# Gate product, transpose of X, expert biases and table loads reordered in the feed phases of an eight-core transformer kernel

### What is the reference?

```python
x = x + attention(layer_norm(x), layer_norm(x))
x = x + attention(layer_norm(x), context)
# feed part, by layer
# 0 (GEGLU):  lin, g = split(h @ Wff1 + b1); y = (lin * (g * sigmoid(1.702 * g))) @ Wff2 + b2
# 1 (MoE):    top 2 of 8 experts by logits h @ rw.T; y = sum gate_e * (gelu(h @ fc1_e.T + b) @ fc2_e.T + b2_e)
# 2 (FFN):    y = relu(h @ w1.T + b1) @ w2.T + b2
# 3 (FFN):    y = gelu(h @ w1 + b1) @ w2 + b2
x = x + y          # h = layer_norm(x), hidden width 512
```

### Which lines change?

In the GEGLU phase the gate product of item n + 1 is issued in step n, ahead of the transpose of `new`, and the twelve fillers of the projection are left out there. In the expert phase VectorE adds the expert biases at the step's start; TensorE transposes `new` at expert 3 and projects it at expert 5 (before: 2 and 4), while V's projection stays at 2; ScalarE's copies move accordingly. In the last attention step before layers 0, 1 and 3's feed phases a one-column activation with the phase's function is issued on ScalarE.

```diff
--- before.py
+++ after.py
@@ -722,8 +722,6 @@
             def routes(n, early):
 
                 if early:
-                    if kind_is(item(n), "moe"):
-                        add_expert_biases(item(n))
                     if kind_is(item(n + 3), "moe"):
                         coefficients(item(n + 3))
                 else:
@@ -807,6 +805,8 @@
                     nc.vector.tensor_copy(MASK[:, 0, :], tile("causal")).then_inc(sem["consts_copied"], 1)
                     nc.vector.tensor_copy(MASK[:, 1, :], tile("causalT")).then_inc(sem["consts_copied"], 1)
 
+                if kind_is(cur, "moe"):
+                    add_expert_biases(cur)
                 split = nxt if nxt and nxt.att else None
                 together = old is not None and old.att or kind_is(old, "ffn")
                 copied = False
@@ -951,6 +951,11 @@
 
                 nc.scalar.activation(TABLE[:, :], NHALF[:, :], ACT.Exp).then_inc(sem["table_set"], 1)
 
+            def feed_table(it):
+
+                func = ACT.Gelu_apprx_sigmoid if it.kind == "geglu" else ACT.Gelu
+                nc.scalar.activation(TABLE[:, :], NHALF[:, :], func).then_inc(sem["table_set"], 1)
+
             def mid_parts(it):
                 p = it.n % 2
                 wait(act, *all_to("qk_resid", it.n))
@@ -1017,7 +1022,7 @@
                 if kind_is(cur, "geglu", "ffn") and nxt and nxt.att:
                     exps_table()
                 if kind_is(cur, "moe"):
-                    for e in range(3):
+                    for e in range(4):
                         hidden(cur, e)
                 if kind_is(item(n + 3), "guide"):
                     act.wait_ge(sem["mask_psum"], 1)
@@ -1025,14 +1030,17 @@
                 if new:
                     turned(new)
                 if kind_is(cur, "moe"):
-                    for e in range(3, 5):
-                        hidden(cur, e)
-                if new and new.att:
+                    hidden(cur, 4)
+                if new and new.att and not kind_is(cur, "moe"):
                     first_parts(new)
-                    if not kind_is(cur, "moe"):
-                        mid_parts(new)
+                    mid_parts(new)
+                if cur and cur.att and nxt and nxt.feed and nxt.layer != 2:
+                    feed_table(nxt)
                 if kind_is(cur, "moe"):
-                    for e in range(5, E):
+                    hidden(cur, 5)
+                    if new and new.att:
+                        first_parts(new)
+                    for e in range(6, E):
                         hidden(cur, e)
                     if not kind_is(nxt, "moe"):
                         exps_table()
@@ -1232,6 +1240,13 @@
 
                 wait(pe, *all_to("hid_done", it.n - 2))
                 fc1(it, T_BANK[it.n % 2], 0, "fc1_psum")
+
+            def start_geglu(it):
+                start_feed(it)
+
+                wait(pe, *all_to("gate_done", it.n - 1))
+                wait(pe, *all_to("hid_done", it.n - 2))
+                fc1(it, T_BANK[0], F, "gate_psum")
 
             def logits(it):
                 wait(pe, *all_to("xT_ready", it.n))
@@ -1386,11 +1401,8 @@
                         project_out(cur)
                     routes(n)
                     continue
-                if kind_is(cur, "geglu"):
-                    start_feed(cur)
-
-                    wait(pe, *all_to("hid_done", n - 1))
-                    fc1(cur, T_BANK[0], F, "gate_psum")
+                if kind_is(cur, "geglu") and not kind_is(old, "geglu"):
+                    start_geglu(cur)
                 elif kind_is(cur, "ffn") and not kind_is(old, "ffn"):
                     start_ffn(cur)
                 elif kind_is(cur, "moe"):
@@ -1406,11 +1418,12 @@
                             if nxt and nxt.att:
                                 turn_maxima(nxt)
                         if e == 2:
+                            project_v(prev)
+                        if e == 3:
                             if kind_is(item(n + 3), "guide"):
                                 block_router(n)
-                            project_v(prev)
                             turn_x(new)
-                        if e == 4:
+                        if e == 5:
                             project(new)
                     routes(n)
                 if not kind_is(cur, "moe"):
@@ -1418,6 +1431,7 @@
                     if kind_is(cur, "ffn") and kind_is(nxt, "ffn"):
                         start_ffn(nxt)
                     if kind_is(cur, "geglu"):
+                        wait(pe, *all_to("hid_done", n - 1))
                         fc1(cur, T_BANK[1], 0, "fc1_psum")
                     if nxt and nxt.att:
                         if new and new.att:
@@ -1428,8 +1442,10 @@
                     if early(far) and cur:
                         scores(far, 0)
                         scores(far, 1)
+                    if kind_is(cur, "geglu") and kind_is(nxt, "geglu"):
+                        start_geglu(nxt)
                     turn_x(new)
-                    project(new, True)
+                    project(new, not (kind_is(cur, "geglu") and kind_is(nxt, "geglu")))
                     if kind_is(cur, "ffn"):
                         fc2(cur, 0)
                     routes(n)
```

### What does the profiler show before the change?

How to read it: one execution, slowest core, us unless ns; L and a number is a source line. 1 busy time by engine, 2 the same in 40 slices (tenths; PEclk the granted TensorE clock), 3 DMA queues, 4 the chain that set the end, 5 groups by cost and what they waited for, 6 DMA issues and landing times.

```text
span 454.0 us, 15150 instructions; the slowest of 8 cores (448.4 to 454.0 us)
## 1 busy us (share of the span) xinstructions
PE 409.9 (90%) x5912; PEld 325.8 (72%) x5912; DVE 267.0 (59%) x928; ACT 210.7 (46%) x522; POOL 83.9 (18%) x164
## 2 busy tenths in 40 slices
PE   7889999778889998989989999999999789999896
PEld 6667677677766776789988996666678656666685
DVE  6688887646788778534234236565563454665741
ACT  6345554343545544266555654334343423335335
POOL 5232221212222211000002011012120311211200
PEclk9899999899899999999999999999798988999999
DMA  4544445006534445000001011102110021122100
GB/s 97 118 118 108 101 101 172 1 3 141 120 86 100 100 104 151 2 1 1 3 0 37 7 31 35 38 14 59 38 37 3 12 59 37 42 52 51 38 1 25
DMA packets 61633, 25.48 MB, mean 56 GB/s; under 512 B 50555, under 2 KB 57212, under 8 KB 61564
## 3 DMA queue, kind: packets, MB, share of 16 engines
q1 hardware_dynamic: 60732, 24.26, 22.8%
q10 hardware_dynamic: 832, 0.26, 0.3%
HBM read 10.08 MB, written 0.26 MB: 23 GB/s over the span
## 4 chain that ended last, share of the span: by engine, by line
issue 63%; PE 16%; POOL 12%; DMA 2%; ACT 2%; DVE 2%; SPq 1%; ACTq 0%; POOLq 0%; DVEq 0%
POOL RSTD L454 4%; POOL PARTS L465 4%; POOL XB L460 3%; PE T L1156 2%; PE OB L1182 2%; PE S L1144 2%; PE MB L1192 1%; DMA W<-weights 1%; PE T L1161 1%; DMA QKS<-PARTS 1%; PE OB L1215 1%; PE S L1125 1%; SPq L307 1%; PE A L1103 1%; PE T L1125 1%
## 5 line engine op out<-in xcount | busy, mean ns | idle before, releaser
L595 DVE TENSOR_REDUCE NEGM<-S 128x4 f32<-128x308 f32 (+1 forms) x144 | 80.4, 575 | 9.4 <-PE S L1144 9.0
L454 POOL TENSOR_TENSOR RSTD<-VE,NHALF 128x1 f32<-128x1 f32 x55 | 30.2, 550 | 182.1 <-DVE VE L540 182.1
L920 ACT ACTIVATE PT<-T 128x512 f32<-128x512 f32 x72 | 41.9, 596 | 45.9 <-PE T L1161 45.4
L920 ACT ACTIVATE PTC<-T 77x512 f32<-77x512 f32 x72 | 40.6, 591 | 48.7 <-PE T L1161 47.7
L602 DVE RECIPROCAL REC<-OB 128x128 f32<-128x128 f32 x36 | 34.5, 957 | 40.4 <-PE OB L1182 40.3
L1156 PE MATMUL T<-QKS 64*128 64x128 bf16 (+1 forms) x576 | 54.6, 223 | 2.9 <-ACT PTC L920 2.0
L465 POOL TENSOR_TENSOR PARTS<-QK,PARTS 128x256 bf16<-128x256 f32 x36 | 24.2, 671 | 171.7 <-ACT PARTS L957 171.7
L1161 PE MATMUL T<-MT,PICK 64*128 64x128 bf16 (+1 forms) x576 | 52.7, 219 | 0.0
L1144 PE MATMUL S<-QKS 64*128 64x128 bf16 (+1 forms) x576 | 47.0, 214 | 3.2 <-DVE NEGM L595 1.7
L1156 PEld LDWEIGHTS T<-QKS 64*128 64x128 bf16 (+1 forms) x576 | 35.5, 104 | 17.2 <-issue 8.8
L1144 PEld LDWEIGHTS S<-QKS 64*128 64x128 bf16 x576 | 27.0, 97 | 24.3 <-issue 14.9
(11 more groups left out here) (147 smaller groups left out, 691.2 us busy)
## 6 DMA issues: line engine op xcount, KB each, us to landing
QKS<-PARTS SPq DMA_DIRECT2D x212, 64.0 KB, 2.1
W<-weights SPq DMA_DIRECT2D x31, 256.0 KB, 3.5
X<-x SPq DMA_DIRECT2D x1, 320.0 KB, 3.8
ROW<-rows SPq DMA_DIRECT2D x1, 320.0 KB, 3.1
TILE<-tiles SPq DMA_DIRECT2D x1, 320.0 KB, 2.9
QKS<-PARTS ACTq DMA_DIRECT2D x4, 64.0 KB, 2.3
ROW<-rows SPq DMA_DIRECT2D x1, 256.0 KB, 3.1
out<-X SPq DMA_DIRECT2D x4, 64.0 KB, 1.8
```

The lines of the kernel that those rows point to most:

```text
L454: nc.gpsimd.tensor_tensor(RSTD[:, p:p + 1], VE[:, p:p + 1], NHALF[:, :], ALU.pow).then_inc(sem["x_rstd"], 1)
L595: nc.vector.tensor_reduce(NEGM[:, it.n % 2, u % 2, u // 2:HH:2], S_BANK[u % 2][:, 0:4 * it.keys].rearrange("p (h k) -> p h k", h=4), AX.X, ...
L920: nc.scalar.activation(probs(it)[0:it.keys, 4 * u:4 * u + 4, :].rearrange("p h s -> p (h s)"), T_BANK[u % 2][0:it.keys, :], ACT.Exp, scale ...
```

### How long did it take before?

| | |
|---|---|
| time, median of 3 runs | 455.5 us (454.36 to 456.77) |
| profiled execution's own time | 456.07 us |
| its span (slowest core) | 454.0 us |
| spans of the 8 cores | 448.4 to 454.0 us |
| PE busy (TensorE products) | 409.9 us, 90% |
| DVE busy (VectorE) | 267.0 us, 59% |
| ACT busy (ScalarE) | 210.7 us, 46% |
| POOL busy (GpSimd) | 83.9 us, 18% |
| 86 to 118 us (GEGLU) | PE busy 24.69 of 32.00 us, clock 0.97 |
| 190 to 276 us (experts) | PE busy 81.17 of 86.00 us, clock 1.00 |

### What happened to the run time?

New time over old: 0.987, so faster.

| | before | after |
|---|---|---|
| time, median | 456.13 us (4 runs, 454.36 to 458.84) | 451.0 us (4 runs, 449.65 to 457.02) |
| ratio to before | | 0.987, 95% interval 0.9829 to 0.9911 |
| profiled execution's own time | 456.07 us | 450.65 us |
| its span (slowest core) | 454.0 us | 448.4 us |
| spans of the 8 cores | 448.4 to 454.0 us | 444.0 to 448.4 us |

The kernel is faster by 1.3%, 5.9 us by the ratio (456.13 x 0.013), 4.1 to 7.8 us by its interval. The ratio leaves out runs in which one half of the chip was disturbed (the 457.02 us among them), so it isn't that of the medians.

The account below looks back on a forecast made before the run. The prediction took TensorE to bound the kernel where the change acts. GEGLU 1.4, tables 1.3 and 0.8, and expert waits 1.6 sum to 5.1 us; 455.5 - 5.1 = 450.4 us, range 447.5 to 453.6.

Parts of the forecast that it names:

- the GEGLU term: GEGLU phase: next item's gate product fills TensorE's gap before X's transpose; 0.35 us less a step, 1.4 us over four.
- the term of the expert biases and the block router: Mixture of experts: TensorE's waits of 0.8 us for XB and 0.8 us for RL both go, 1.6 us.
- TensorE bounds the feed phases: Both places of the change: TensorE is 90% busy, so its own waits are kernel time; other engines' idle time is not.
- Tables loaded ahead: Loading ahead gives back 1.3 us in the mixture of experts, 0.8 us in the last feed phase; GEGLU's table costs nothing.
- The way to slower: GEGLU phase: with T0 not free, four steps each grow by 1.16 us, only the tables' gain stays: 458.0 us; slower 0.05.

### Why the prediction of 450.4 us came true, and where two of its terms were off

The time fell from 456.13 to 451.0 us (ratio 0.987, 0.9829 to 0.9911), against a forecast of 450.4 us. The main cause is the expert phase: its 82.7 us became 78.6 us on all eight cores, as TensorE, which otherwise issues nearly without gaps there, no longer stands still for most of what VectorE and a table load kept it waiting for (its idle time in that stretch fell from 4.8 to 1.2 us on the slowest core). The forecast sum of 5.1 us was close to the 5.3 us that the traces account for, but that is luck: the GEGLU term was 1.15 us too large and the term of the expert biases and the block router 1.15 us too small.

- **TensorE bounds the feed phases, so its waits there are time of the kernel.** Held for the experts, and not for the last step of the GEGLU phase, as told below. In the expert phase every wait that went came back in full: the expert phase's order alone gave 2.75 us, the tables alone 1.3 us there, and both together 4.05 us. Nothing was given back behind the phase; at full clock the stretch to the next feed phase is 72.9 us with and without the change.
- **The experts' waits for the expert biases and for the block router, booked at 1.6 us.** Right in kind, too small. Each went (the biases alone gave 0.75 us), but two further waits of 0.43 us went with them: the transpose of the next X stood right behind V's projection and had to wait until VectorE had copied V out of the same bank. With an expert's products between the two, that copy is hidden: with the later transpose and projection alone both waits were gone and the phase 2.0 us shorter. The order alone gave 2.75 us: 0.77 + 0.77 + 0.43 + 0.43 = 2.4 us in named waits, and some 0.35 us that no single gap shows.
- **Tables loaded ahead, booked at 1.3 and 0.8 us, nothing for GEGLU's.** Right in kind, and in the last feed phase 0.2 us too small: 1.3 and 1.0 us with the tables alone, and the GEGLU phase unchanged. The load of 1.283 us moved from behind the first product into 4.4 us of ScalarE's idle time. The Trainium skill, in "ScalarE: Activation LUTs", section "What ACT_TABLE_LOAD costs", states 1283 ns for a load, which this trace shows to the nanosecond (1283). It adds a drain of about 1380 ns, 2.66 us for a switch; an estimate from that page's figure is that the wait of 1.70 us would have gone altogether. This trace doesn't agree: the wait fell by 1.28 us to 0.42 us, the moved load began 0.02 us after the end of the activation ahead of it, and the next activation 0.01 us after the load's end.
- **The next gate product ahead of the transpose, booked at 0.35 us in each of four steps, 1.4 us.** This step failed: it gave 0.25 us. The length of a middle step was right (5.5 to 5.6 us against 5.8 to 6.1), and that the product waits for its bank had been foreseen. What the sum left out are the phase's two ends. The starts of X's transposes in the five steps, counted from the phase's first product, were, in the timeline of one and the same core of each trace:

| kernel | step 1 | 2 | 3 | 4 | 5 |
|---|---|---|---|---|---|
| before | 1.9 | 7.7 | 13.5 | 19.6 | 27.4 us |
| changed | 3.4 | 8.2 | 13.8 | 19.3 | 27.1 us |
| GEGLU part alone, first transpose left ahead | 1.8 | 6.8 | 12.4 | 17.9 | 25.7 us |

In the changed kernel 1.5 us are lost before the first transpose, and the four intervals behind it are shorter by 1.0, 0.2, 0.6 and 0.0 us. At the entry the gate product has nothing to fill: X was normalised in time before, and the product waits for ScalarE to have read the gates' one bank, with the transpose, a copy of the context and the item's second product queued behind it. That costs 1.5 us at the first transpose, 0.5 us at the second. With the first step's transpose alone put back ahead of the product the reorder gains 1.7 us (27.4 to 25.7) instead of 0.25. A part of these 1.7 us is no loss avoided but an old wait hidden: TensorE waited 1.16 us for the context's copy in the kernel before too, and with the transpose put back it doesn't, so that the second transpose comes 0.9 us earlier than before the change. At the far end, from the fourth transpose to the fifth, both kernels take 7.8 us: a chain from the projection through the remainder of Q and K, two row maxima, their split and X's addition on VectorE fills it, here in the changed kernel's timeline:

```profile
113.56 0.44 PE L1111 MATMUL A<-XT,W 128*64 128x128 f32 x4 [0.64 <-ACT XT L927]
...
115.11 0.61 DVE L632 SCALAR_TENSOR_TENSOR QK<-A,BQK,PARTS 128x128 f32<-128x128 f32 x2 [1.17 <-issue]
...
115.64 1.28 DVE L595 TENSOR_REDUCE NEGM<-S 128x4 f32<-128x512 f32 x2
...
118.22 0.28 DVE L618 TENSOR_TENSOR X<-OB,XB 128x128 f32<-128x128 f32 x1
...
120.42 0.33 PE L1087 MATMUL A<-TILE,XN 128*128 128x128 f32 x1 [1.76 <-DVE XN L546]
```

TensorE's 1.16 us gate product used to lie beside that chain at no cost; taken away from there it saves nothing. That the chain sets this part is read from the trace; no run shortened it.

- **The way to slower (458.0 us: every GEGLU step longer by the product's 1.16 us, fillers missing).** It didn't come. The waiting for the bank is real, but 0.4 to 0.8 us a step, and less than the gap it replaces in all steps but the first. The fillers left out are 36 (TensorE executed 5876 instructions against 5912), in three projections, as the first step has nothing to project. Leaving them out, together with the new order, cost no time that shows, though right behind the phase the clock was lower. From 118 to 150 us the granted clock was 0.89 to 0.91 on five of eight cores in the changed kernel, and likewise with the GEGLU part alone (before: 0.84 on one core, 0.95 or more on the others). But from the phase's last transpose to the first expert product the median was 74.6 us over the 16 cores of these two traces, and 74.6 us over the 40 cores of the five traces with the old GEGLU phase; with the GEGLU part alone the kernel's time was not above before (ratio 0.9956, 0.9924 to 0.9988). No run left out the fillers alone.

The forecast also started from 455.5 us, the median of three runs; from the 456.13 us of four runs the same 5.1 us give 451.0 us.

Two things stay open. The 0.35 us of the expert phase are one. The other is the sum of the parts: the three parts, each timed alone, came to 0.9956, 0.996 and 0.9907, which multiply to 0.982, a larger gain than the whole's 0.987; their intervals are wide enough for that, but that of the GEGLU part begins at 0.5 us of gain, a little above what its schedule shows.

### What carries over to other kernels?

Where one engine issues nearly without gaps, list its waits in that stretch one by one: here each that went was worth its full length. Moving an instruction behind an independent block can remove its own wait and that of whatever was queued right behind it. A product pulled ahead in a loop must be costed at the first and the last turn too: at the first there may be no gap to fill and a single buffer still in use, and at the last the product may have lain beside a chain of another engine, so that moving it frees nothing. A table load belongs into the idle time in which the engine waits for its first input. And where a trace shows a lower clock behind a change, measure the time of the stretches behind it before calling it a cost.

### What did the runs show of the hardware?

A table load that was followed by an activation at once cost its 1.283 us and no more: 192.08 + 1.28 = 193.36 us, next activation at 193.37 us, the one before it ended at 191.60 + 0.46 = 192.06 us. With TensorE at its full clock (2.4 GHz, granted clock 1.00) the expert phase of one kernel took the same time within 0.1 us on all eight cores in most traces, and within 0.2 us in every one (82.7 to 82.8 us with the GEGLU part alone); in the attention phases the granted clock differed by core (118 to 150 us: 0.84 to 1.00 before, 0.89 to 1.00 after), and the unchanged stretch behind the experts took 72.93 us on one core and 76.66 us on another of the same execution. A change of a few tenths of a per cent is seen in such a kernel by stretch and not by its total.
